# Small rank products of the middle pairs: three float32r matmuls for one fp32 matmul, and one block split moved to the front of its lists

## The chip, the cores and the metric

The kernel runs on one core of one Trainium2 chip. The metric is the device time of one execution in microseconds: 426.42 us, the median of three runs (425.97 to 426.63). Engines: TensorE (PE, its weight loads are listed apart as PEld), VectorE (DVE), ScalarE (ACT), GpSimd (POOL), and SyncE (SP), which issues nearly all DMAs.

## The reference, cut to what matters

```python
def _L0_cond_ref(x, embedding, ...):            # x [64, 64, 1024], embedding [64, 128]
    h = gelu(embedding @ W0 + b0); h = gelu(h @ W1 + b1)
    att = softmax(h @ W2 + b2)                   # [64, 8]
    agg_w = einsum('bk,koi->boi', att, weight[..., 0])   # a 64x64 matrix per batch
    return einsum('boi,bih->boh', agg_w, x) + (att @ bias_k)[:, :, None]

def _L0_ffn_ref(x, weight, bias, lora_A, lora_B, lora_start_indices):
    y = einsum('bsd,od->bso', x, weight) + bias  # weight [1024, 1024]
    ...                                          # A, Bw: adapter of the batch, rank 16
    lo = einsum('bsr,bor->bso', einsum('bsd,brd->bsr', x, A), Bw)
    return y + where(use_lora, lo, 0)

out = x + _L0_ffn_ref(_L0_cond_ref(x, cond_128, ...), ...)
```

## The kernel before

The 64 batches of 64 rows make 32 tiles of 128 rows, and two tiles make a pair: 16 pairs, numbered from 0. The kernel multiplies x by the feed-forward weights first and mixes the channels afterwards. The weights have 1024 columns and 48 more for the low-rank factors A, 1072 in all.

**Products.** Pairs 0 and 1 are done plainly (`plain`). From pair 2 on, a pair's product is done with seven half-size products, P1 to P7, on sums of blocks of x and of weights. A value is kept as two float32r parts, high and low (`_hi`, `_lo`), and a product adds hi*hi, hi*lo and lo*hi. ScalarE rounds the high part (`left_high`, `z_high`, `blk_high`), and VectorE subtracts it from the value for the low part (`left_low`, `z_low`, `blk_low`). A product is 24 matmuls of 268 columns. VectorE adds the products up to four quadrants: 11 and 12 belong to tile 0 of the pair, 21 and 22 to tile 1. They too are split, into z_hi and z_lo.

**Mixing.** `mix_z(q, i, h)` multiplies half h of tile i by the block of mixing matrices, three matmuls of 512 columns with blk_hi, blk_lo, z_hi and z_lo and a fourth (L1313) that adds the low-rank part and the biases from t_parts and b_sel. `add_x` (L976) adds x.

**The small rank product.** The last 48 columns of quadrants 12 and 22 are x times the factors A. `p_chain` on VectorE (L946 to L952) picks the batch's adapter and writes p_sel, 96 columns for each tile. `mix_p(q, i)` (L1285) multiplies p_sel, as 96 weights a row, by the tile's mixing block blk_f, 128 moving columns, in fp32. The profile has two loads and two matmul records for each of these. The result, in t_ps or spare_ps, is split into t_parts by `t_high` and `t_low`.

**What sets the order.** Every engine has a list written out by hand, and engines wait for each other's semaphores. `all_pairs` (L343) writes a `body(q)` once for pair 2, once as a hardware loop over pairs 3 to 14, and once for pair 15. In the loop a semaphore's target is worked out in a register, which the lists below show as ISA or REGISTER_ALU rows, some of which carry a wait. In body q TensorE runs P1, then the two rank products of pair q-1, tile 1 first (L1393), then P2, P6, P7, P5, P3 and P4 with the mixing of pair q-1 between them. The splits of pair q-1's mixing block for tile 1, `blk_high(q - 1, 1)` (L824) and `blk_low(q - 1, 1)` (L1151), stand in body q behind those of quadrants 21 and 22. SP reloads blk_f for pair q (`reload_blk`, L528) once the rank products and block splits of pair q-1 are done.

Of the kernel before, what the change touches and what calls it, by code (L numbers as in the profile page):

```python
# [12 lines left out]
P = 128  # L13
# [77 lines left out]
def adaln_ffn(nc, x, x_t, cond_pack, b2, mixw, bias_k, wa, up_b, b_rows, w_rows, a_rows, starts, consts, out):  # L91
# [14 lines left out]
    with ctx:  # L106
        def sb(name, shape, dt=F32):
            return ctx.enter_context(nc.sbuf_tensor(name, shape, dt))
# [12 lines left out]
        def sem(name):  # L121
            return ctx.enter_context(nc.semaphore(name))
# [54 lines left out]
        p_own = sb("p_own", [P, NLORA, RANK])  # L177
        p_sum = sb("p_sum", [P, RANK])

        b_cols = sb("b_cols", [P, WN, LR])  # L180
        b_red = sb("b_red", [P, WN, NLORA])
        ws_col = sb("ws_col", [P, NCASE, WN])
        ws_hi = sb("ws_hi", [NCASE * WN, P], F32R)
# [140 lines left out]
        p_owned = sem("p_owned")  # L324
        p_summed = sem("p_summed")
        p_ready = [sem(f"p_ready{i}") for i in range(2)]
        t_mixed = sem("t_mixed")
        t_hi_ready = sem("t_hi_ready")
        t_lo_ready = sem("t_lo_ready")
# [10 lines left out]
        def is_pair(q, n):  # L340
            return isinstance(q, int) and q == n
# [23 lines left out]
        def tile_by(q, i):  # L365

            return q * 2 + (2 - i)

        def blk_by(q, i):

            return q * 2 + (i + 1)
# [249 lines left out]
        def _(act):  # L621
# [47 lines left out]
            def z12_high(q):  # L669
                act.wait_ge(c12_made, q)  # L670
                act.wait_ge(half_done, half_by(q - 1, 0, 1))
                z_high("12", u[:, 0, :, :])
# [6 lines left out]
            def z21_high(q):  # L679
                act.wait_ge(c21_made, q * NPART)  # L680
                act.wait_ge(half_done, half_by(q - 1, 1, 1))
                z_high("21", u[:, 2, :, :])
# [6 lines left out]
            def blk_high(q, i):  # L689
# [4 lines left out]
                    act.wait_ge(blk_in[i], q * 16 * SLOTS)  # L694
                act.activation(blk_hi[:, i, :], blk_f[:, i, :], ACT.Copy).then_inc(blk_hi_ready, 1)

            def t_high(q, i):
                act.wait_ge(t_mixed, tile_by(q, i))
                act.activation(t_parts[0:MISC, i, :], tile_ps[i][0:MISC, 0:P], ACT.Copy).then_inc(t_hi_ready, 1)
# [117 lines left out]

            def body(q):
                more = not is_pair(q, LAST)
                z21_high(q - 1)  # L820
                if not is_pair(q, PLAIN_PAIRS):
                    left_high(q, "A22", (q - 1, "P4"))
                z22_high(q - 1)
                blk_high(q - 1, 1)  # L824
                if not is_pair(q, PLAIN_PAIRS):
                    copy_p1(q)
                    for i in (1, 0):
                        t_high(q - 1, i)
                left_high(q, "S1", (q, "P1"))
                left_high(q, "S4", (q, "P2"))  # L830
                z11_high(q)
                if more:
                    left_high(q + 1, "S3", (q, "P7"))
                    left_high(q + 1, "A11", (q, "P5"))
                    blk_high(q, 0)
                    left_high(q + 1, "A12", (q, "P3"))
                    z12_high(q)
                    left_high(q + 1, "S2", (q, "P6"))
                else:
                    blk_high(q, 0)  # L840
                    z22_high(q)
                    blk_high(q, 1)
                    t_high(q, 1)
                    z12_high(q)
                    t_high(q, 0)
                    act.wait_ge(half_done, half_by(q - 1, 1, 1))
                    for n in range(NPART):
                        z21_high_last(n)
# [4 lines left out]
        def _(dve):  # L853
# [90 lines left out]
            def p_chain(q, i, order, source):  # L944

                dve.tensor_tensor(p_own[:], source.rearrange("p (a r) -> p a r", a=NLORA),  # L946
                                  row_masks[:, q * 2 + i, :].unsqueeze(2).to_broadcast([P, NLORA, RANK]),
                                  ALU.mult).then_inc(p_owned, 1)
                dve.wait_ge(p_owned, q * 2 + (order + 1))
                dve.reduce_sum(p_sum[:], p_own[:].rearrange("p a r -> p r a"), AX_X).then_inc(p_summed, 1)  # L950
                dve.wait_ge(p_summed, q * 2 + (order + 1))
                dve.tensor_tensor(p_sel[:, i, :].rearrange("p (g r) -> p g r", r=RANK),  # L952
                                  p_sum[:].unsqueeze(1).to_broadcast([P, GROUPS * SLOTS, RANK]),
                                  const["slots"].unsqueeze(2).to_broadcast([P, GROUPS * SLOTS, RANK]),
                                  ALU.mult).then_inc(p_ready[i], 1)

            def blk_low(q, i):
                dve.wait_ge(blk_hi_ready, blk_by(q, i))
# [156 lines left out]
            def body(q):  # L1115
                more = not is_pair(q, LAST)
                if is_pair(q, PLAIN_PAIRS):
                    z_low(1, "21", u[:, 2, :, :])
                    z_low(1, "22", c22_raw[:])
                    blk_low(1, 1)  # L1120
                    left_low(q, "S1")
                    left_low(q, "S4")
                    make_u2(q)
                    left_sum(q + 1, "S1")
                    left_sum(q + 1, "S3")
                    make_u3(q)
                    add_x(1, 0, 0)
                    z_low(q, "11", u[:, 1, :, :])
                    add_x(1, 0, 1)
                    left_low(q + 1, "S3")  # L1130
                    make_u4(q)
                    make_c22(q)
                    p_22(q)
                    add_x(1, 1, 0)
                    left_low(q + 1, "A11")
                    left_sum(q + 1, "S2")
                    blk_low(q, 0)
                    make_c12(q)
                    p_12(q)
                    make_c21(q, 0)  # L1140
                    left_low(q + 1, "A12")
                    make_c21(q, 1)
                    z_low(q, "12", u[:, 0, :, :])
                    left_low(q + 1, "S2")
                    left_sum(q + 1, "S4")
                    add_x(1, 1, 1)
                    return
                z_low(q - 1, "21", u[:, 2, :, :])
                left_low(q, "A22")
                z_low(q - 1, "22", c22_raw[:])  # L1150
                blk_low(q - 1, 1)  # L1151
                for i in (1, 0):
                    t_low(q - 1, i)
                left_low(q, "S1")
                make_c11(q)
                left_low(q, "S4")
                add_x(q - 1, 0, 0)
                if more:
                    left_sum(q + 1, "S1")
                    left_sum(q + 1, "S3")  # L1160
                make_u2(q)
                add_x(q - 1, 0, 1)
                z_low(q, "11", u[:, 1, :, :])
                if not more:
                    blk_low(q, 0)
                make_u3(q)
                if more:
                    left_low(q + 1, "S3")
                add_x(q - 1, 1, 0)
                if not more:  # L1170
                    add_x(q - 1, 1, 1)
                make_u4(q)
                make_c22(q)
                p_22(q)
                if more:
                    left_low(q + 1, "A11")
                    blk_low(q, 0)
                    left_sum(q + 1, "S2")
                else:
                    z_low(q, "22", c22_raw[:])  # L1180
                    blk_low(q, 1)
                make_c12(q)
                p_12(q)
                if more:
                    make_c21(q, 0)
                    left_low(q + 1, "A12")
                    make_c21(q, 1)
                    z_low(q, "12", u[:, 0, :, :])
                    left_low(q + 1, "S2")
                    left_sum(q + 1, "S4")  # L1190
                    add_x(q - 1, 1, 1)
                else:
                    z_low(q, "12", u[:, 0, :, :])
                    for i in (1, 0):
                        t_low(q, i)
                    make_c21(q, 0)
                    z21_low_last(0)
                    make_c21(q, 1)
                    z21_low_last(1)
                    for h in range(NH):  # L1200
                        add_x(q, 0, h)
                    for h in range(NH):
                        add_x(q, 1, h, group_x[:, h, :])
# [4 lines left out]
        def _(pe):  # L1208
# [62 lines left out]
            def products(q, *names):  # L1271
                for name in names:
                    for part in range(NPART):
                        product(q, name, part)

            def mix_p(q, i):
                pe.wait_ge(p_ready[i], q + 1)
# [94 lines left out]
            def body(q):  # L1372
# [17 lines left out]
                    products(q, "P4")  # L1390
                    return
                for i in (1, 0):
                    mix_p(q - 1, i)  # L1393
                products(q, "P2")
                mix_z(q - 1, 0, 0)
                products(q, "P6")
# [72 lines left out]
```

## Time and profile before

| | us |
|---|---|
| median of three runs | 426.42 (425.97 to 426.63) |
| the profiled execution | 426.37 |
| its span, first to last instruction | 424.5 |
| TensorE matmuls, busy | 420.1 (99%) |
| TensorE weight loads, busy | 406.0 (96%) |
| VectorE, busy | 318.9 (75%) |
| ScalarE, busy | 159.8 (38%) |
| idle of VectorE before make_u4 (L924), for TensorE | 25.5 in 13 waits |

Busy time is the time of the records, and TensorE's overlap: a matmul's record is longer than the distance to the next one. What a matmul costs in a row of matmuls is read from the starts. A weight load is a record of its own and runs beside the matmul ahead of it.

### The profile page before, as it was taken

To read this page: it belongs to the slowest core of one execution; us is meant where nothing else is said; L and a number is where in the kernel's file an instruction comes from. 1 tells how busy PE (TensorE), PEld (TensorE's weight loads), DVE (VectorE), ACT (ScalarE), POOL (GpSimd) and SP (SyncE) were. 2 spreads that over 40 slices of the span, in tenths; PEclk is the share of its full clock that TensorE was granted. 3 is DMA by queue.
4 is the path that set the end of the run, shared out by engine and by line. 5 is a ranking of instruction groups with operands and counts; after the bars stand their busy time and mean duration, and the time that the engine had idled before them with its cause. 6 is when DMAs were issued, how large, how long until landed. Compare 5 with 4: busy or idle time off the path is not lost.

```text
span 424.5 us, 9786 instructions
## 1 busy us (share of the span) xinstructions
PE 420.1 (99%) x3176; PEld 406.0 (96%) x3176; DVE 318.9 (75%) x607; ACT 159.8 (38%) x305; POOL 4.0 (1%) x16
## 2 busy tenths in 40 slices
PE   9999999999999999999999999999999999999996
PEld 9999998999999999999999999999999999999995
DVE  3698967987776868767696776869677685967666
ACT  4778883342331414233141422414132241413311
POOL 2001000000000000000000000000000000000000
PEclk9999999999999999999999999999999999999999
DMA  7997846848464363845536374563637546364455
GB/s 259 315 307 170 294 138 220 269 141 240 145 186 147 118 206 108 238 144 173 160 110 196 125 239 143 160 173 109 188 134 221 160 137 187 111 191 138 145 177 203
DMA packets 37504, 76.69 MB, mean 181 GB/s; under 512 B 14808, under 2 KB 17020, under 8 KB 37488
## 3 DMA queue, kind: packets, MB, share of 16 engines
q1 hardware_dynamic: 37200, 75.93, 57.8%
q10 hardware_dynamic: 288, 0.55, 0.4%
q8 instruction: 9, 0.15, 0.2%
q14 instruction: 7, 0.06, 0.0%
HBM read 57.69 MB, written 18.77 MB: 180 GB/s over the span
## 4 chain that ended last, share of the span: by engine, by line
PE 99%; DVE 0%; issue 0%; DVEq 0%
PE group_a L1267 39%; PE group_x L1267 29%; PE out_ps L1306 10%; PE group_x L1240 6%; PE group_a L1240 6%; PE out_ps L1313 3%; PE spare_ps L1211 2%; PE t_ps L1285 1%; PE spare_ps L1285 1%; PE spare_ps L1330 0%; PE out_ps L1330 0%; PE group_x L1306 0%; DVE xo L976 0%; PE group_x L1313 0%; PE t_ps L1319 0%; PE out_ps L1365 0%
## 5 line engine op out<-in xcount | busy, mean ns | idle before, releaser
L1267 PE MATMUL group_a<-wa_hi,xs 128*128 128x268 f32 x896 | 175.7, 287 | 0.0
L1267 PEld LDWEIGHTS group_a<-wa_hi,xs 128*128 128x128 f32 x896 | 143.4, 188 | 1.8
L1267 PE MATMUL group_x<-wa_hi,xs 128*128 128x268 f32 x672 | 132.4, 287 | 0.0
L1267 PE MATMUL group_a<-wa_lo,xs 128*128 128x268 f32 x448 | 128.2, 286 | 0.0
L1267 PEld LDWEIGHTS group_x<-wa_hi,xs 128*128 128x128 f32 x672 | 107.5, 188 | 0.7
L648 ACT ACTIVATE xs<-raw 128x512 fp32r<-128x512 f32 x84 | 52.5, 626 | 121.9 <-PE group_x L1267 80.9
L1267 PE MATMUL group_x<-wa_lo,xs 128*128 128x268 f32 x336 | 96.2, 286 | 0.0
L1267 PEld LDWEIGHTS group_a<-wa_lo,xs 128*128 128x128 f32 x448 | 84.5, 189 | 1.7
L656 ACT ACTIVATE z_hi<-u 128x536 fp32r<-128x536 f32 x44 | 28.6, 653 | 94.7 <-PE out_ps L1313 83.0
L1267 PEld LDWEIGHTS group_x<-wa_lo,xs 128*128 128x128 f32 x336 | 63.3, 188 | 0.7
L901 DVE TENSOR_TENSOR xs<-raw,xs 128x512 fp32r<-128x512 f32 x84 | 57.7, 688 | 2.2 <-ACT xs L648 2.1
L976 DVE TENSOR_TENSOR xo<-out_ps,xo 128x512 f32<-128x512 f32 x62 | 42.3, 686 | 4.5 <-PE out_ps L1313 3.6
L942 DVE TENSOR_TENSOR z_lo<-u,z_hi 128x536 fp32r<-128x536 f32 x44 | 31.2, 710 | 0.0
L924 DVE TENSOR_TENSOR u<-group_a,u 128x536 f32<-128x536 f32 x14 | 10.0, 717 | 25.5 <-PE group_a L1267 25.5
L1240 PE MATMUL group_x<-wa_hi,xs 128*128 128x268 f32 x144 | 25.8, 292 | 0.0
L1240 PE MATMUL group_a<-wa_hi,xs 128*128 128x268 f32 x144 | 25.3, 288 | 0.0
L1306 PE MATMUL out_ps<-z_hi,blk_hi 128*128 128x512 f32 x62 | 24.6, 396 | 0.0
L1306 PE MATMUL out_ps<-z_lo,blk_hi 128*128 128x512 f32 x62 | 24.5, 395 | 0.0
L1306 PE MATMUL out_ps<-z_hi,blk_lo 128*128 128x512 f32 x62 | 24.5, 395 | 0.0
L1313 PE MATMUL out_ps<-b_sel,t_parts 104*128 104x512 f32 x62 | 24.5, 395 | 0.0
L919 DVE TENSOR_TENSOR u<-group_x,u 128x536 f32<-128x536 f32 x14 | 10.0, 717 | 17.9 <-PE group_x L1267 17.9
L1240 PEld LDWEIGHTS group_x<-wa_hi,xs 128*128 128x128 f32 x144 | 21.4, 188 | 0.4 <-issue 0.2
(141 smaller groups left out, 464.8 us busy)
## 6 DMA issues: line engine op xcount, KB each, us to landing
xo<-in_x SPq DMA_DIRECT2D x32, 512.0 KB, 4.1
out<-xo SPq DMA_DIRECT2D x30, 512.0 KB, 2.7
b_sel<-up_scratch SPq DMA_DIRECT2D x64, 192.0 KB
raw<-in_x_t SPq DMA_DIRECT2D x36, 256.0 KB, 4.4
raw<-in_x_t SPq DMA_DIRECT2D x14, 512.0 KB, 5.4
wn_sb<-in_w_rows SPq DMA_DIRECT2D x8, 512.0 KB, 7.5
w_raw<-in_wa SPq DMA_DIRECT2D x6, 536.0 KB, 9.7
mix_scratch<-mix SPq DMA_DIRECT2D x1, 1024.0 KB, 6.4
```

What stands on the lines that cost most here:

```text
L648: act.activation(xs[:, PLACE[name], 0, :], left_raw(name), ACT.Copy).then_inc(xs_hi_ready[name], 1)
L656: act.activation(quad(z_hi, name), source, ACT.Copy).then_inc(z_hi_ready[name], 1)
L901: dve.tensor_tensor(xs[:, place, 1, :], left_raw(name), xs[:, place, 0, :].bitcast(F32), ALU.subtract).then_inc(xs_lo_ready[name], 1)
L919: dve.tensor_tensor(u[:, 2, :, :], acc_x, u[:, 0, :, :], ALU.add).then_inc(u3_made, 1)
L924: dve.tensor_tensor(u[:, 0, :, :], acc_a, u[:, 0, :, :], ALU.add).then_inc(u4_made, 1)
L942: dve.tensor_tensor(quad(z_lo, name), source, quad(z_hi, name).bitcast(F32), ALU.subtract).then_inc(z_lo_ready[name], 1)
L976: dve.tensor_tensor(xo[:, i, HALVES[h]], out_ps[h][:] if result is None else result, xo[:, i, HALVES[h]], ALU.add).then_inc(half_added, 1)
L1211: pe.matmul(spare_ps[:, 0:P], idle[:], idle[:], start=True, stop=True)
L1240: mm = pe.matmul(group[:, part, 0:PART], xs[:, place, x_part, own], w_part[:, c, cols], start=(j == 0 and c == 0 and k == 0), stop=(j == 1 ...
L1267: mm = pe.matmul(group[:, part, 0:PART], xs[:, place, x_part, own], w_part[:, c, cols], start=(c == 0 and k == 0), stop=(c == HK - 1 and k ...
L1306: pe.matmul(result, blk[:, i, :], z[:, i, HALVES[h]], start=k == 0, stop=False)
L1313: pe.matmul(result, t_parts[0:UP_ROWS, i, :], b_sel[0:UP_ROWS, i, HALVES[h]], start=False, stop=True).then_inc(half_done, 1)
```

## The change

The rank products of pairs 2 to 14, which are done in the bodies of pairs 3 to 15, go from one fp32 matmul to three float32r matmuls (`mix_p_split`): p_hi with blk_hi, p_hi with blk_lo, p_lo with blk_hi. p_hi and p_lo are new: ScalarE's `p_high` and VectorE's `p_low` split p_sel, once for each tile, in the body of the pair itself. They lie over b_cols, which is needed only at the start. The rank products of pairs 0, 1 and 15 stay fp32. Since a rank product now needs blk_lo, the split of tile 1's block moves to the front of the lists of ScalarE and VectorE in the bodies of pairs 3 to 15.

```diff
+        b_place = slab("b_slab", WN * LR * 4)
+        b_cols = at("b_cols", [P, WN, LR], b_place)
+
+        p_hi = at("p_hi", [P, 2, MISC], b_place, F32R)
+        p_lo = at("p_lo", [P, 2, MISC], b_place + 2 * MISC * 4, F32R)
...
+            def p_high(q, i):
+                act.wait_ge(p_ready[i], q + 1)
+                if is_pair(q, PLAIN_PAIRS):
+                    act.wait_ge(b_red_ready, 1)
+                else:
+                    act.wait_ge(t_mixed, tile_by(q - 1, i))
+                act.activation(p_hi[:, i, :], p_sel[:, i, :], ACT.Copy).then_inc(p_hi_ready, 1)
...
+                if not is_pair(q, PLAIN_PAIRS):
+                    blk_high(q - 1, 1)
                 z21_high(q - 1)
...
                 z22_high(q - 1)
-                blk_high(q - 1, 1)
+                if is_pair(q, PLAIN_PAIRS):
+                    blk_high(1, 1)
...
                     blk_high(q, 0)
+                    p_high(q, 1)
                     left_high(q + 1, "A12", (q, "P3"))
                     z12_high(q)
+                    p_high(q, 0)
                     left_high(q + 1, "S2", (q, "P6"))
...
+            def p_low(q, i):
+                dve.wait_ge(p_hi_ready, p_by(q, i))
+                dve.tensor_tensor(p_lo[:, i, :], p_sel[:, i, :], p_hi[:, i, :].bitcast(F32), ALU.subtract).then_inc(p_lo_ready, 1)
...
+                blk_low(q - 1, 1)
                 z_low(q - 1, "21", u[:, 2, :, :])
                 left_low(q, "A22")
                 z_low(q - 1, "22", c22_raw[:])
-                blk_low(q - 1, 1)
...
                     make_c21(q, 0)
+                    p_low(q, 1)
                     left_low(q + 1, "A12")
                     make_c21(q, 1)
                     z_low(q, "12", u[:, 0, :, :])
+                    p_low(q, 0)
                     left_low(q + 1, "S2")
...
+            def mix_p_split(q, i):
+
+                pe.wait_ge(p_lo_ready, p_by(q, i))
+                pe.wait_ge(blk_lo_ready, blk_by(q, i))
+                pe.wait_ge(t_lo_ready, tile_by(q - 1, i))
+                for k, (p_part, blk) in enumerate(((p_hi, blk_hi), (p_hi, blk_lo), (p_lo, blk_hi))):
+                    mm = pe.matmul(tile_ps[i][0:MISC, 0:P], p_part[:, i, :], blk[:, i, :], start=k == 0, stop=k == 2)
+                mm.then_inc(t_mixed, 1)
...
                 for i in (1, 0):
-                    mix_p(q - 1, i)
+                    mix_p_split(q - 1, i)
                 products(q, "P2")
```

On TensorE, in the loop over pairs 3 to 14, this stands between P1 (group_a) and P2 (group_x) before; spare_ps is the result of tile 1, t_ps that of tile 0:

```order
L1283 ISA [waits p_ready1]
L1284 ISA [waits blk_in1]
L1285 MATMUL spare_ps<-blk_f,p_sel 96x128 [waits t_lo_ready]
L1284 REGISTER_ALU [waits blk_in0,p_ready0]
L1285 MATMUL t_ps<-blk_f,p_sel 96x128 [waits t_lo_ready]
L1267 MATMUL group_x<-wa_hi,xs 128x268 [waits c12_made,xs_lo_A12]
```

And in the changed kernel:

```order
L1309 ISA
L1310 REGISTER_ALU [waits p_lo_ready]
L1311 ISA [waits blk_lo_ready]
L1313 MATMUL spare_ps<-blk_hi,p_hi 96x128 [waits t_lo_ready]
L1313 MATMUL spare_ps<-blk_lo,p_hi 96x128
L1313 MATMUL spare_ps<-blk_hi,p_lo 96x128
L1309 REGISTER_ALU
L1310 REGISTER_ALU [waits p_lo_ready]
L1311 REGISTER_ALU [waits blk_lo_ready]
L1313 MATMUL t_ps<-blk_hi,p_hi 96x128 [waits t_lo_ready]
L1313 MATMUL t_ps<-blk_lo,p_hi 96x128
L1313 MATMUL t_ps<-blk_hi,p_lo 96x128
```

Two matmuls (two records each) became six, the waits for blk_f and p_sel became waits for blk_lo and p_lo, and each tile has three register rows ahead of it.

On VectorE, the end of the loop's body, the branch, and the front of the next pass (pair 15's, which has the loop's front). xs from raw is left_low of S2 ahead of the branch and of A22 behind it, xo is add_x. Before:

```order
L942 TENSOR_TENSOR z_lo<-u,z_hi 128x536 [waits z_hi_12]
L901 TENSOR_TENSOR xs<-raw,xs 128x512 [waits xs_hi_S2]
L894 REGISTER_ALU
L896 TENSOR_TENSOR raw<-raw 128x512 [waits xs_lo_A12,s_made]
L975 REGISTER_ALU [waits x_in1]
L976 TENSOR_TENSOR xo<-out_ps,xo 128x512 [waits half_done]
L346 REGISTER_ALU
L346 COMPARE_AND_BRANCH
L942 TENSOR_TENSOR z_lo<-u,z_hi 128x536 [waits z_hi_21]
L901 TENSOR_TENSOR xs<-raw,xs 128x512 [waits xs_hi_A22]
L942 TENSOR_TENSOR z_lo<-c_raw,z_hi 128x536 [waits z_hi_22]
L959 TENSOR_TENSOR blk_lo<-blk_f,blk_hi 128x128 [waits blk_hi_ready]
```

In the changed kernel, from the same z_lo on:

```order
L965 TENSOR_TENSOR z_lo<-u,z_hi 128x536 [waits z_hi_12]
L981 REGISTER_ALU
L982 TENSOR_TENSOR p_lo<-p_sel,p_hi 128x96 [waits p_hi_ready]
L924 TENSOR_TENSOR xs<-raw,xs 128x512 [waits xs_hi_S2]
L917 REGISTER_ALU
L919 TENSOR_TENSOR raw<-raw 128x512 [waits xs_lo_A12,s_made]
L1002 REGISTER_ALU [waits x_in1]
L1003 TENSOR_TENSOR xo<-out_ps,xo 128x512 [waits half_done]
L352 REGISTER_ALU
L352 COMPARE_AND_BRANCH
L986 TENSOR_TENSOR blk_lo<-blk_f,blk_hi 128x128 [waits blk_hi_ready]
L965 TENSOR_TENSOR z_lo<-u,z_hi 128x536 [waits z_hi_21]
```

blk_lo moved from behind the splits of 21, A22 and 22 to ahead of them, and p_lo of tile 0 came in ahead of S2; p_lo of tile 1 stands a few rows earlier, ahead of A12.

## Rows read from the trace of the kernel before

**Rows 1.** Page, parts 1 and 2: busy us of each engine; granted clock by slice.
```profile
PE 420.1 (99%) x3176; PEld 406.0 (96%) x3176; DVE 318.9 (75%) x607; ACT 159.8 (38%) x305; POOL 4.0 (1%) x16
...
PEclk9999999999999999999999999999999999999999
```

**Rows 2.** Waits of TensorE, all of them: who for whom, us, times, longest.
```profile
PE spare_ps L1211 <- DVE idle L854: 1.1, 1, 1.1
```

**Rows 3.** Chain in order of time: start us, us, engine, tile, line, count.
```profile
142.22 2.97 PE group_a L1267 x24
145.62 2.96 PE group_x L1267 x24
148.58 0.70 PE out_ps L1306 x3
149.51 2.98 PE group_a L1267 x24
```

**Rows 4.** Timeline, TensorE between P1 and P2: start, us (xN: merged).
```profile
144.90 0.29 PEld L1285 LDWEIGHTS spare_ps<-blk_f,p_sel 128*96 128x96 f32 x2
145.02 0.38 PE L1285 MATMUL spare_ps<-blk_f,p_sel 128*96 128x128 f32 x2
...
145.46 0.19 PEld L1267 LDWEIGHTS group_x<-wa_lo,xs 128*128 128x128 f32 x1
```

**Rows 5.** Timeline, TensorE around the 64-column matmuls of line 1341.
```profile
11.83 0.31 PEld L1341 LDWEIGHTS t_ps<-cond_all 128*128 128x128 f32 x2
11.95 0.33 PE L1341 MATMUL t_ps<-cond_all 128*128 128x64 f32 x2
12.06 0.19 PEld L1240 LDWEIGHTS group_x<-wa_hi,xs 128*128 128x128 f32 x1
...
12.17 0.19 PEld L1240 LDWEIGHTS group_x<-wa_lo,xs 128*128 128x128 f32 x1
```

**Rows 6.** Timeline, the last rank product (pair 15, tile 0).
```profile
414.94 0.26 DVE L952 TENSOR_TENSOR p_sel<-p_sum,const_all 128x96 f32<-128x96 f32 x1
...
415.25 0.24 PEld L1285 LDWEIGHTS t_ps<-blk_f,p_sel 128*96 128x96 f32 x2
...
415.44 0.19 PEld L1267 LDWEIGHTS group_a<-wa_hi,xs 128*128 128x128 f32 x1
```

**Rows 7.** Timeline, VectorE, pairs 5 and 6; in brackets its idle time and releaser.
```profile
121.12 0.29 DVE L959 TENSOR_TENSOR blk_lo<-blk_f,blk_hi 128x128 fp32r<-128x128 f32 x1
...
135.40 0.72 DVE L924 TENSOR_TENSOR u<-group_a,u 128x536 f32<-128x536 f32 x1 [1.94 <-PE group_a L1267]
...
140.32 0.26 DVE L952 TENSOR_TENSOR p_sel<-p_sum,const_all 128x96 f32<-128x96 f32 x1
140.49 0.43 DVE L938 TENSOR_TENSOR u<-group_a,u 128x268 f32<-128x268 f32 x1
...
144.21 0.71 DVE L942 TENSOR_TENSOR z_lo<-u,z_hi 128x536 fp32r<-128x536 f32 x1
...
146.07 0.29 DVE L959 TENSOR_TENSOR blk_lo<-blk_f,blk_hi 128x128 fp32r<-128x128 f32 x1
...
148.62 0.72 DVE L908 TENSOR_TENSOR u<-group_x,u 128x536 f32<-128x536 f32 x1 [1.16 <-PE group_x L1267]
```

**Rows 8.** Timeline, a mix_z that waits for an add_x.
```profile
70.37 0.69 DVE L976 TENSOR_TENSOR xo<-out_ps,xo 128x512 f32<-128x512 f32 x1 [2.32 <-PE out_ps L1313]
...
71.18 0.19 PEld L1306 LDWEIGHTS out_ps<-z_hi,blk_hi 128*128 128x128 f32 x1 [0.42 <-issue]
```

**Rows 9.** Timeline, ScalarE, where the new operations come in.
```profile
138.36 0.63 ACT L648 ACTIVATE xs<-raw 128x512 fp32r<-128x512 f32 x1 [2.13 <-PE group_x L1267]
139.73 0.65 ACT L656 ACTIVATE z_hi<-u 128x536 fp32r<-128x536 f32 x1 [0.74 <-DVE u L934]
...
143.87 0.29 ACT L695 ACTIVATE blk_hi<-blk_f 128x128 fp32r<-128x128 f32 x1
```

**Rows 10.** Timeline, SP's issues of the block loads.
```profile
127.71 2.50 SPq L414 DMA_DIRECT2D blk_f<-mix_scratch  x4
```

More of the change, by code:

```diff
@@ L178, in adaln_ffn @@
         p_sum = sb("p_sum", [P, RANK])
-        b_cols = sb("b_cols", [P, WN, LR])
+        b_place = slab("b_slab", WN * LR * 4)
+        b_cols = at("b_cols", [P, WN, LR], b_place)
+        p_hi = at("p_hi", [P, 2, MISC], b_place, F32R)
+        p_lo = at("p_lo", [P, 2, MISC], b_place + 2 * MISC * 4, F32R)
         b_red = sb("b_red", [P, WN, NLORA])
@@ L326, in adaln_ffn @@
         p_ready = [sem(f"p_ready{i}") for i in range(2)]
+        p_hi_ready = sem("p_hi_ready")
+        p_lo_ready = sem("p_lo_ready")
         t_mixed = sem("t_mixed")
@@ L367, in tile_by, with p_by @@
             return q * 2 + (2 - i)
+        def p_by(q, i):
+            return q * 2 + (2 - i - 2 * PLAIN_PAIRS)
         def blk_by(q, i):
@@ L1185, in body @@
                     make_c21(q, 0)
+                    p_low(q, 1)
                     left_low(q + 1, "A12")
@@ L1188, in body @@
                     z_low(q, "12", u[:, 0, :, :])
+                    p_low(q, 0)
                     left_low(q + 1, "S2")
```

## The prediction

> **What bounds the kernel now.** I read the page first, then TensorE's waits, then the chain in order of time, then single stretches of the timeline. The page has TensorE busy for 99% of the span and its clock at the upper of its two levels in every slice [rows 1]; the only time it waits for another engine is 1.1 us at the start [rows 2]. So a time is saved or lost only where TensorE's own work gets shorter or longer, or where a new wait reaches it. The chain shows the place of the change. In pair 6 product P1 begins at 142.22 and lasts 2.97, P2 begins at 145.62 [rows 3]: between them lie the two small rank products, 145.62 - 145.19 = 0.43 us. The single rows give the same: the first fp32 pass opens at 145.02, and the second weight load of P2, which starts when P2's first matmul does, at 145.46 [rows 4], so 0.44 us for the two tiles. Each tile has two records, and four of 0.11 us make that. This is the stretch that the change rewrites, in the 13 bodies of pairs 3 to 15 (26 of the 32 rank products; those of pairs 0, 1 and 15 stay fp32).
>
> **The change part by part.** *Six matmuls for two.* Each tile now needs three float32r matmuls of 128 columns behind three loads of 96 weights, instead of two passes of fp32. Two things can limit them: the stream of moving columns and the loads.
>
> The stream: 24 matmuls of 268 columns take 2.96 us, 0.1233 each, and four of 512 take 149.51 - 148.58 = 0.93, 0.2325 each [rows 3]. That is 0.000448 us for a column and 0.003 fixed, so 128 columns stream in about 0.06 us. No row has a float32r matmul narrower than 268, so this is an extrapolation.
>
> The loads: where a matmul is short, the next one follows at the pace of the weights. At 11.95 two matmuls of 64 columns run behind loads of 128 weights [rows 5]. The load that follows each of them starts when that matmul really starts, at 11.95, 12.06 and 12.17: 0.11 us apart, although 64 columns, in two passes, would need only half of the 0.11 of [rows 4]. A load does not begin before the matmul in front of it has begun, so one load, not two, is hidden beside a matmul. The last of these loads (12.06 to 12.17) is a float32r one, so it has the same pace. For 96 weights there is one bare row: the load at 415.25 came late, and the next tile's load at 415.44 starts with the second matmul, 0.11 after the first pass began: that pass began at 415.33, 0.08 after its load [rows 6]. In proportion to 0.11 for 128 weights, 96 need 0.0825. This is longer than 0.06, so I take 0.0825 for a matmul.
>
> The six: the first load hides beside P1's last matmul (0.12 long). Then five steps of 0.0825, and the last step is P2's first load of 128 weights, 0.11: 0.41 + 0.11 = 0.52 us against 0.44. That is +0.08 a pair, 13 pairs: **+1.0 us**. The change replaces four passes of 0.11 by six steps that are bound by loads. The ends: if the loads cost nothing, 6 x 0.06 = 0.36, -0.07 to -0.08 a pair, -1.0 us; if a narrow float32r matmul cost as much as a whole fp32 one, 6 x 0.22 = 1.32, +0.88 a pair, +11.4 us.
>
> The row shows 0.08 us for 96 weights [rows 6]. The Trainium skill, "TensorE: Matmul & The Clock Gate", section "LDWEIGHTS (loading the stationary operand)", puts a load at its columns over 1.2 GHz, 80 ns for 96; the trace agrees. By its section "Back-to-back issue gap" an isolated gap is N/2.4 + 2.5 ns, 56 ns for 128 columns, by which the six would take 0.33 us and the kernel would gain 0.1 x 13 = 1.3 us; but the same section gives about 81 ns for a stream of load and matmul pairs of 128 columns, by which it loses, and the rows side with the second.
>
> *A new wait.* Before, the rank product of tile 1 needed blk_f and p_sel, both early. Now it needs blk_lo of tile 1, which in the old order was made after it, at 146.07 [rows 7]. The change moves it to the front of VectorE's list. It cannot start sooner than the work before it in VectorE's queue: the list has no idle time between 135.40, where it waits for P5, and that place, apart from its own small chain. The old front of the list, z_lo of quadrant 21, started at 144.21 [rows 7]. Two p_low are added in between, 128x96 each; p_sel has this size, and its successor starts 0.17 later (140.32 to 140.49). So blk_lo starts at 144.21 + 0.34 = 144.55 and ends 0.29 later [rows 7], at 144.84. TensorE would like to load at 144.90 and to multiply at 145.02 [rows 4].
>
> How long after the release does a load start? p_sel ended at 415.20 and the load came at 415.25, 0.05 [rows 6]; add_x ended at 71.06 and the load came at 71.18, 0.12 [rows 8]. In the first case the wait that came last stood on the load itself; the second, a mix_z, has three waits of its own (blk_lo, z_lo, half_added) ahead of its load. The new matmul has three too, and its wait for blk_lo stands on a register step ahead of the load, so I take 0.12: the load comes at 144.96, its matmul 0.08 later at 145.04, a stall of 0.02. Behind the waiting step queue tile 0's three register steps, which until then ran far ahead of the matmuls and now cannot. No row shows what such a step takes. From below it is nothing; from above I give each the 0.12 of [rows 8]: 0.36 us against 0.25 that tile 1's three matmuls cover, a stall of 0.11. By the nearest row I take the upper end, 0.02 + 0.11 = 0.13 a pair, 13 pairs: **+1.7 us**. The ends: 0, and, if each p_low takes its recorded 0.26 instead of 0.17 [rows 6], another 0.18 a pair, together +4.0 us.
>
> *What is hidden.* The two p_high on ScalarE, about 0.3 each like blk_hi at 143.87, come where it stood idle 2.13 and 0.74 us [rows 9]; p_hi of tile 0 delays S2's high part by some 0.5 us, but VectorE comes to that only after A12, the second half of c21, z_lo of 12 and p_low, over 1.5 us later. ScalarE's blk_high has the wait that z21_high had, and stands ahead of it. VectorE's 0.34 us end in its idle time of 1.16 before the next sum of P2 [rows 7]; were that cover gone, make_c11 would be 0.34 late, and P6 (2.97 us) still stands between it and P7, which waits for it. SP's queue keeps its order: the block loads that wait for blk_lo and t_mixed went out at 127.71 [rows 10], 6 us after that blk_lo began at 121.12 [rows 7]. The two tiles over b_cols wait only in pair 2, for a reduction long done.
>
> **The sum.** 426.37 us of the profiled execution (424.5 of span, 1.87 around it) + 1.0 + 1.7 = 429.1; the median of the runs shown is 426.42, 0.05 more: **429.2 us**. A measurement of this kernel can tell 0.2%, 0.85 us, from no change.
>
> **The rivals.**
> - *Pace alone* (0.22): the load pace holds, but the new wait stays covered, since blk_lo at 144.84 is ahead of 145.02: +1.0, 427.5. For it: nothing in the rows shows a register step at all. Against: 0.18 us of margin is about one release and one load.
> - *Loads hidden* (0.10), the other side: float32r loads of 96 weights run under the matmul before, and the stream's 0.06 sets the pace. For it: in P1 and P2 every load hides. Against: there a matmul lasts 0.12 and a load 0.11. It decides if the step between the new matmuls is under 0.066, (0.44 - 0.11) / 5. Price -1.0: 425.4, provided that the wait is covered too.
> - *VectorE late* (0.12): blk_lo ends at 145.0 or after, and the stall is 0.3 a pair: 426.4 + 1.0 + 4.0 = 431.4. For it: the added chain leaves under 0.2 us. Against: the pace of 0.17 is seen in every pair.
> - *Narrow matmuls cost more* (0.05): float32r under 268 columns at the price of fp32: 437.8. For it: no row excludes it. Against: the two widths seen lie on one line with almost nothing fixed.
>
> **How the numbers follow.** My forecast has 0.5, between 428.3 and 430.1; 0.01 is left over for faster. The range from 427.0 to 431.5 holds it, most of the pace alone and most of the late VectorE; outside are the hidden loads, the narrow price and the edges. Faster by over 0.2% (under 425.57): half of the hidden loads, 0.06. Within 0.2% (to 427.27): the other half and the lower part of the pace alone, 0.10. Slower: 0.84.
>
> **What would show it.** In the profile after: loads of the new matmuls 0.08 us apart, not 0.06 or 0.11; P2's second load 0.5 to 0.7 us after the first new matmul opened (0.44 before); a late first load in tile 1 or tile 0; blk_lo ending near 144.8 on this pair's scale, 0.2 before P1 ends; a pair 0.1 to 0.3 us longer. I am wrong about the wait if no load of the new line is late, and about the pace if the steps are shorter than 0.066.

## The result and the profile after

The changed kernel takes **429.27 us** (median of six runs, 428.94 to 429.83), the kernel before, run beside it, 426.27 (six runs, 425.83 to 426.63). The ratio is 1.0072, 95% interval 1.0061 to 1.0083: 3.0 us slower, beyond the 0.2% that can be told. The forecast was 429.2, for two reasons priced at 1.0 and 1.7 us: 2.7 us on a kernel before of 426.4, where 3.0 on 426.3 were measured. The traces show both, but the second in other places than I had put it. The profiled execution took 429.19 us, its span is 427.4, 2.9 more than before.

The page after, busy us of each engine and the granted clock, against [rows 1]:

```profile
PE 422.5 (99%) x3202; PEld 407.8 (95%) x3202; DVE 323.3 (76%) x633; ACT 167.5 (39%) x331; POOL 4.0 (1%) x16
...
PEclk9999999999999999999999999999999999999999
```

VectorE and ScalarE have 26 operations more each (the two splits in 13 pairs). TensorE has 26 records more, and the clock is at its upper level throughout, so nothing here comes from the clock.

TensorE's waits after, all of them (who for whom, us in total, times, longest), against [rows 2]:

```profile
PE spare_ps L1242 <- DVE idle L877: 1.1, 1, 1.1
PE spare_ps L1313 <- DVE blk_lo L986: 0.5, 1, 0.5
```

There is one new wait, on blk_lo, and it occurs once, not in 13 pairs. To find the rest I went to the single rows. VectorE and TensorE around the rank products in the body that the forecast calls pair 6, from the timeline (start us, us; these rows lie 0.93 later than those of [rows 4]). Counted from the loop's first pass, pair 3, this is the body of pair 5, with the rank products of pair 4; it is called body 5 from here on.

```profile
145.49 0.28 DVE L986 TENSOR_TENSOR blk_lo<-blk_f,blk_hi 128x128 fp32r<-128x128 f32 x1
...
145.83 0.29 PE L1298 MATMUL group_a<-wa_hi,xs 128*128 128x268 f32 x1
145.91 0.16 PEld L1313 LDWEIGHTS spare_ps<-blk_hi,p_hi 128*96 128x96 f32 x1
145.95 0.26 PE L1313 MATMUL spare_ps<-blk_hi,p_hi 128*96 128x128 f32 x1
146.00 0.16 PEld L1313 LDWEIGHTS spare_ps<-blk_lo,p_hi 128*96 128x96 f32 x1
...
146.08 0.17 PEld L1313 LDWEIGHTS spare_ps<-blk_hi,p_lo 128*96 128x96 f32 x1
...
146.22 0.16 PEld L1313 LDWEIGHTS t_ps<-blk_hi,p_hi 128*96 128x96 f32 x1
...
146.39 0.17 PEld L1313 LDWEIGHTS t_ps<-blk_hi,p_lo 128*96 128x96 f32 x1
...
146.47 0.19 PEld L1298 LDWEIGHTS group_x<-wa_hi,xs 128*128 128x128 f32 x1
...
146.58 0.19 PEld L1298 LDWEIGHTS group_x<-wa_lo,xs 128*128 128x128 f32 x1
```

Read the starts of the loads. From 146.00 to 146.08, from 146.30 (left out here) to 146.39 and on to 146.47 they are 0.08 to 0.09 apart: the pace. P1's last matmul starts at 145.83, but the first new load, which should start with it, comes at 145.91, 0.14 after blk_lo ended (145.77); the second load shows that the first matmul really began at 146.00, 0.05 after its modelled 145.95.
I measured that stretch, from the end of P1 to P2's second weight load, in all 13 bodies. Before it is 0.441 in each. After:

| body | stretch, us | more than before | of it pace | of it wait and steps |
|---|---|---|---|---|
| 3 | 1.376 | 0.935 | 0.10 | 0.84 |
| 4 to 14 | 0.615 to 0.651, mean 0.628 | 0.187 x 11 = 2.06 | 1.08 | 0.98 |
| 15 | 0.536 | 0.095 | 0.10 | 0.00 |
| sum | | 3.09 | 1.27 | 1.82 |

The split into the two columns uses 0.098 for a pair's pace, which experiment 1 measures. The sum lies close to the 2.9 of the spans and the 3.0 of the medians; in the profiled runs body 3's P1 also begins its last matmul 0.15 sooner after the change (94.85, before 95.00), and 3.09 - 0.15 is 2.94.

Body 3 is where the one listed wait lies. VectorE and TensorE there, timeline after:

```profile
92.22 0.44 DVE L961 TENSOR_TENSOR u<-group_a,u 128x268 f32<-128x268 f32 x1 [0.28 <-PE group_a L1298]
...
94.85 0.29 PE L1298 MATMUL group_a<-wa_hi,xs 128*128 128x268 f32 x1
...
95.18 0.28 DVE L986 TENSOR_TENSOR blk_lo<-blk_f,blk_hi 128x128 fp32r<-128x128 f32 x1
...
95.60 0.16 PEld L1313 LDWEIGHTS spare_ps<-blk_hi,p_hi 128*96 128x96 f32 x1 [0.68 <-issue]
...
95.99 0.16 PEld L1313 LDWEIGHTS t_ps<-blk_hi,p_hi 128*96 128x96 f32 x1
```

From 92.22 on VectorE has work without a gap and reaches blk_lo at 95.18. P1's last matmul starts at 94.85 and, by the distance of such matmuls in [rows 3], is done at 94.97. blk_lo ends at 95.46, 0.49 after that instead of 0.18 before. The row's [0.68 <-issue] is the same wait: the releaser was not matched on this row, but the view of waits names it. Tile 0's load comes 0.39 behind tile 1's here, 0.14 more than three steps of the pace. The chain before says why body 3 differs:

```profile
89.37 5.92 PE group_a L1267 x48
```

In body 2 no mixing stands between P4 and P1 of the next body: 48 product matmuls run in one piece, where ahead of body 5's P1 the chain has a mixing of 0.93 us (141.29 to 142.22). TensorE therefore comes to this rank product some 0.8 us earlier, measured by VectorE's list: before the change the old front of that list starts 0.03 after P1's end in body 3, and 0.80 to 0.81 before it in each of bodies 4 to 15.

### The profile page after: what moved, and what is told of

It reads as the page before. It is cut to its first block, busy times and chain, and to the rows that moved or that the text cites. A ratio compares the mean times of both kernels' runs of the same rounds, so it can differ in the third digit from the quotient of the medians.

```text
span 427.4 us, 9940 instructions
## 1 busy us (share of the span) xinstructions
PE 422.5 (99%) x3202; PEld 407.8 (95%) x3202; DVE 323.3 (76%) x633; ACT 167.5 (39%) x331; POOL 4.0 (1%) x16
## 4 chain that ended last, share of the span: by engine, by line
PE 98%; DVE 1%; issue 0%; DVEq 0%
PE group_a L1298 38%; PE group_x L1298 29%; PE out_ps L1346 10%; PE group_x L1271 6%; PE group_a L1271 6%; PE out_ps L1353 3%; PE spare_ps L1242 2%; PE t_ps L1313 1%; PE spare_ps L1313 1%; PE spare_ps L1370 0%; PE out_ps L1370 0%; PE group_x L1346 0%; DVE xo L1003 0%; PE t_ps L1325 0%; DVE z_lo L965 0%
```

## The experiments

Ratios are against the kernel before, run on the same chip beside each one. Diffs are against the changed kernel unless said.

**1. The split made a body earlier.** `blk_high` and `blk_low` of tile 1 go to the end of the body of the pair itself, so that nothing is late; the three matmuls stay.

```diff
-                if not is_pair(q, PLAIN_PAIRS):
-                    blk_high(q - 1, 1)
...
                     left_high(q + 1, "S2", (q, "P6"))
+                    blk_high(q, 1)
...
-                blk_low(q - 1, 1)
...
                     z_low(q, "12", u[:, 0, :, :])
+                    blk_low(q, 1)
                     p_low(q, 0)
```

> The split of tile 1's block goes one step further ahead, to the end of the body before (behind z_lo of 12), some 1.9 us before TensorE needs it; in pair 3 too. Theory (pace of the weight loads, and a late blk_lo with the register steps behind it): only the pace is left, 13 pairs of +0.083: 426.3 + 1.1 = 427.4 us, and no late load in the trace. Rival (the wait costs nothing, all of the +3.0 us lies in the six matmuls and the helpers): 429.3 us as the changed kernel.

Measured: 427.54 (427.23 to 428.02), ratio 1.0031 (1.0020 to 1.0042). TensorE in body 5, timeline:

```profile
144.67 0.17 PEld L1313 LDWEIGHTS spare_ps<-blk_hi,p_hi 128*96 128x96 f32 x1
144.80 0.16 PEld L1313 LDWEIGHTS spare_ps<-blk_lo,p_hi 128*96 128x96 f32 x1
144.88 0.16 PEld L1313 LDWEIGHTS spare_ps<-blk_hi,p_lo 128*96 128x96 f32 x1
144.97 0.17 PEld L1313 LDWEIGHTS t_ps<-blk_hi,p_hi 128*96 128x96 f32 x1
...
145.33 0.19 PEld L1298 LDWEIGHTS group_x<-wa_lo,xs 128*128 128x128 f32 x1
```

The first load starts with P1's last matmul, and tile 0's keeps the pace. Each of the 13 stretches is 0.538 to 0.540, 0.098 more than before; 13 of them are 1.27 us, and the medians differ by 1.3. That is the pace by itself. The other 1.7 us went with the late split. Of the versions with the whole three matmuls this is the fastest, and it is still slower than the kernel before.

**2. The late split, without the steps behind it.** blk_lo is made where the changed kernel makes it, but the waits are gathered ahead of tile 1, blk_lo's last and, in the loop, on the load itself; tile 0 has none left.

```diff
-                pe.wait_ge(p_lo_ready, p_by(q, i))
-                pe.wait_ge(blk_lo_ready, blk_by(q, i))
-                pe.wait_ge(t_lo_ready, tile_by(q - 1, i))
+                if i == 1:
+                    pe.wait_ge(t_lo_ready, tile_by(q - 1, 0))
+                    pe.wait_ge(p_lo_ready, p_by(q, 0))
+                    pe.wait_ge(blk_lo_ready, blk_by(q, 1))
```

> The changed kernel with blk_lo as late as there, but the waits of both tiles are put together ahead of tile 1, blk_lo last, so that it stands on the load itself, and tile 0 has no wait and no register step. Theory (register steps behind the late wait): the loop's eleven passes lose their stalls of 0.10, 11 x 0.10 = 1.1 us, and pair 3 keeps its 0.85: 428.1 us. Rival (it is the lateness of blk_lo alone, steps cost nothing): 429.3 us.

Measured: 427.93 (427.70 to 428.10), ratio 1.0036 (1.0022 to 1.0049). VectorE and TensorE in body 5, timeline:

```profile
145.13 0.28 DVE L986 TENSOR_TENSOR blk_lo<-blk_f,blk_hi 128x128 fp32r<-128x128 f32 x1
...
145.47 0.29 PE L1298 MATMUL group_a<-wa_hi,xs 128*128 128x268 f32 x1
145.47 0.17 PEld L1314 LDWEIGHTS spare_ps<-blk_hi,p_hi 128*96 128x96 f32 x1
...
145.60 0.16 PEld L1314 LDWEIGHTS spare_ps<-blk_lo,p_hi 128*96 128x96 f32 x1
...
145.77 0.17 PEld L1314 LDWEIGHTS t_ps<-blk_hi,p_hi 128*96 128x96 f32 x1
...
146.13 0.19 PEld L1298 LDWEIGHTS group_x<-wa_lo,xs 128*128 128x128 f32 x1
```

blk_lo still ends only 0.18 before P1 does, yet the load follows it after 0.06 instead of 0.14, in time for P1's last matmul, and tile 0 is not late. The 0.06 is set by that matmul, with which the load starts; where the load stood waiting, in body 3, it came 0.05 after blk_lo (timeline):

```profile
95.07 0.28 DVE L986 TENSOR_TENSOR blk_lo<-blk_f,blk_hi 128x128 fp32r<-128x128 f32 x1
...
95.41 0.16 PEld L1314 LDWEIGHTS spare_ps<-blk_hi,p_hi 128*96 128x96 f32 x1 [0.60 <-DVE blk_lo L986]
```

The stretches of the loop from body 4 on are 0.538 to 0.540 again, as in experiment 1. So in the loop it was not the time of blk_lo alone that cost, but the steps between the release and the load and those queued behind it. The edit takes both away at once; it doesn't part them. The rows of body 5 above do, in part: of the 0.09 lost there, tile 0's late load is 0.05 to 0.06. Body 15 is written out, with fixed targets in place of registers, and loses little in either kernel. Timeline of the changed kernel there:

```profile
396.76 0.28 DVE L986 TENSOR_TENSOR blk_lo<-blk_f,blk_hi 128x128 fp32r<-128x128 f32 x1
...
397.10 0.29 PE L1298 MATMUL group_a<-wa_hi,xs 128*128 128x268 f32 x1
397.11 0.16 PEld L1313 LDWEIGHTS spare_ps<-blk_hi,p_hi 128*96 128x96 f32 x1
```

blk_lo ends at 397.04, the load comes 0.07 later, with P1's last matmul, and the stretch is 0.536. In experiment 2 the same place reads:

```profile
395.60 0.28 DVE L986 TENSOR_TENSOR blk_lo<-blk_f,blk_hi 128x128 fp32r<-128x128 f32 x1
...
395.99 0.16 PEld L1314 LDWEIGHTS spare_ps<-blk_hi,p_hi 128*96 128x96 f32 x1
```

Here the wait for blk_lo stands on a semaphore step of its own ahead of the load, without a register, and the load still comes 0.11 to 0.12 after the release (395.88), with a stretch of 0.549. So a step with a wait between release and load has a price even with a fixed target, 0.07 in one body and 0.11 to 0.12 in the other. Why the two differ was not tested.

The wait in body 3 is untouched by this edit (view of waits):

```profile
PE spare_ps L1314 <- DVE blk_lo L986: 0.4, 1, 0.4
```

Its stretch is 1.155, 0.62 more than the pace gives. That one is real lateness of VectorE. Of the 0.84 that body 3 loses in the changed kernel the other 0.22 went with the steps.

**3. Half the columns.** On top of experiment 1 the new matmuls stream 64 columns. The kernel leaves out the other half of these rank products.

```diff
-                    mm = pe.matmul(tile_ps[i][0:MISC, 0:P], p_part[:, i, :], blk[:, i, :], ...)
+                    mm = pe.matmul(tile_ps[i][0:MISC, 0:P // 2], p_part[:, i, :], blk[:, i, 0:P // 2], ...)
```

> The early split, and each of the new matmuls streams 64 columns in place of 128: the other half of the rank product is left out in pairs 2 to 14. Theory (loads of 96 weights set the pace): nothing changes against the early split, 427.4 us. Rival (the stream of columns sets it): 6 x 0.03 less a pair, 13 pairs, -2.3 us: 425.1 us.

Measured: 427.32 (427.18 to 428.47), ratio 1.0028 (1.0018 to 1.0038). Loads in body 5, timeline:

```profile
144.88 0.16 PEld L1313 LDWEIGHTS spare_ps<-blk_lo,p_hi 128*96 128x96 f32 x1
144.96 0.16 PEld L1313 LDWEIGHTS spare_ps<-blk_hi,p_lo 128*96 128x96 f32 x1
145.04 0.17 PEld L1313 LDWEIGHTS t_ps<-blk_hi,p_hi 128*96 128x96 f32 x1
```

The steps are 0.08 as before, with half the columns. The stream doesn't set the pace.

**4. 128 weights in place of 96.** On top of experiment 1 each load reads 128 columns of p_hi or p_lo, 32 of them the other tile's; the result has 32 rows that nobody reads. Two waits that go with this, left out below, are moved to tile 0's part.

```diff
...
-                    mm = pe.matmul(tile_ps[i][0:MISC, 0:P], p_part[:, i, :], blk[:, i, :], ...)
+                    wide = p_part[:].rearrange("p t c -> p (t c)")[:, i * (2 * MISC - P):i * (2 * MISC - P) + P]
+                    mm = pe.matmul(tile_ps[i][:, 0:P], wide, blk[:, i, :], ...)
```

> The early split, and each of the new matmuls loads 128 weights in place of 96, some of them of the other tile; the 32 rows more go nowhere. Theory (loads set the pace, 0.11 for 128): five steps of 0.0275 more a pair, 13 pairs, +1.8 us against the early split: 429.2 us. Rival (the stream sets it): 427.4 us, no change.

Measured: 429.09 (428.85 to 429.67), ratio 1.0070 (1.0056 to 1.0084). Loads in body 5, timeline:

```profile
145.05 0.19 PEld L1314 LDWEIGHTS spare_ps<-blk_lo,p_hi 128*128 128x128 f32 x1
145.16 0.19 PEld L1314 LDWEIGHTS spare_ps<-blk_hi,p_lo 128*128 128x128 f32 x1
```

The step is 0.11 now, the stretch 0.671 to 0.673. The pace goes with the weights: for 96 it is 0.081 to 0.085, for 128 0.108 to 0.112. The Trainium skill, "TensorE: Matmul & The Clock Gate", section "LDWEIGHTS (loading the stationary operand)", gives a load its columns over 1.2 GHz, 80 and 107 ns; both steps agree within 5 ns.

**5. The split at its old place.** The three matmuls, with blk_high and blk_low of tile 1 behind the splits of quadrant 22, as before the change. ScalarE's part of the edit is left out below.

```diff
...
-                blk_low(q - 1, 1)
                 z_low(q - 1, "21", u[:, 2, :, :])
                 left_low(q, "A22")
                 z_low(q - 1, "22", c22_raw[:])
+                blk_low(q - 1, 1)
```

> The three matmuls with the block split of tile 1 left at its old place, behind the splits of 21, A22 and 22. Theory (TensorE waits for blk_lo): by the old order it ends 1.7 us after P1 does, so the pair waits some 1.9 and loses 2.1 with the pace and the steps, 13 pairs: 426.3 + 27 = 453 us. Rival (the wait is hidden): 427 to 429 us.

Measured: 458.16 (457.68 to 459.62), ratio 1.0747 (1.0731 to 1.0763), 5 us over what was expected. TensorE's waits for the rank products:

```profile
PE spare_ps L1310 <- DVE blk_lo L983: 20.6, 12, 2.3
PE spare_ps L1310 <- issue: 1.6, 1, 1.6
```

I read the second line as the thirteenth wait, with its releaser unmatched: 22.2 us in 13 pairs, 1.7 each. The move of the split to the front is what makes the change bearable. Where the other 5 us lie shows in the clock, stretches from body 5 on (us, then busy us and count of PE, PEld, DVE, ACT, POOL, then granted clock, DMA share, GB/s; the first two rows are a whole body each):

```profile
124.30:151.30 27.00, 25.34 (x191) 24.40 (x190) 19.51 (x40) 8.72 (x18) 0.00 (x0) 1.00 0.46 150
151.30:179.80 28.50, 26.84 (x191) 25.94 (x190) 19.50 (x40) 8.72 (x18) 0.00 (x0) 0.94 0.45 142
153.00:154.00 1.00, 0.93 (x8) 0.94 (x9) 0.12 (x1) 0.37 (x2) 0.00 (x0) 0.87 0.95 184
154.00:155.00 1.00, 1.00 (x6) 1.00 (x6) 0.83 (x3) 0.69 (x2) 0.00 (x0) 0.50 0.60 53
...
156.00:157.00 1.00, 1.00 (x6) 1.00 (x6) 0.00 (x0) 0.00 (x0) 0.00 (x0) 0.50 1.02 408
157.00:158.00 1.00, 1.00 (x10) 1.00 (x9) 0.00 (x0) 0.00 (x0) 0.00 (x0) 0.93 1.01 414
```

The same 191 matmuls take 1.5 us longer in the second body, and in it the clock stands at 0.50, the lower of its two levels, for some 3 us. Ahead of that TensorE had waited 1.66 us for blk_lo. Over the span the mean clock is 0.985, against 0.999 before: 0.014 x 457.8 = 6.4 us, an estimate. The profiled run took 459.62, the longest of the four; the other three have 0.989, by the same estimate some 4.6 us. The waits themselves came out as expected: the 13 stretches together are 27.6 us longer than before (27 were expected), the span 33.3, so that 5.7 lie outside the stretches.

**6. The helpers alone.** All of the change but the matmuls: p_hi and p_lo are made, the split stands at the front, and the rank products are fp32 as before.

```diff
-                    mix_p_split(q - 1, i)
+                    mix_p(q - 1, i)
```

> All of the change but the three matmuls: p_high, p_low and the moved split are there, the rank products stay fp32 as before. Theory (all of the loss is on TensorE): 426.3 us, no change from before. Rival (ScalarE's and VectorE's added work, 52 instructions, delays something that TensorE needs): up to 429.3 us, the changed kernel's time.

Measured: 426.25 (425.84 to 426.61), ratio 0.9998 (0.9989 to 1.0007). The stretch is 0.441, as before. VectorE and TensorE in body 5, timeline:

```profile
144.19 0.28 DVE L986 TENSOR_TENSOR blk_lo<-blk_f,blk_hi 128x128 fp32r<-128x128 f32 x1
...
144.54 0.29 PEld L1325 LDWEIGHTS spare_ps<-blk_f,p_sel 128*96 128x96 f32 x2
...
145.10 0.19 PEld L1298 LDWEIGHTS group_x<-wa_lo,xs 128*128 128x128 f32 x1
```

blk_lo stands as late against P1's end as in the changed kernel, and no rank product waits for it. The 52 added operations cost nothing that this measurement can tell.

No version that I ran beats the kernel before. One that streams blk_hi and blk_lo as one operand of 256 columns, two loads a tile in place of three, was not tried; the two halves of its result would then have to be added.

## Why the prediction was right, and where it was not

**The pace: right, a little small.** The step was forecast at 0.0825 from the bare row of [rows 6] and is 0.081 to 0.085. The forecast gave +0.08 a pair and 1.0 us; experiment 1 measures 0.098 and 1.3. Of the missing 0.017 (0.098 against 0.5225 - 0.441) the longer steps explain 5 x 0.0015 = 0.008; most of the other 0.009 is in the forecast's subtraction, whose 0.441 begins at P1's end and whose 0.5225 at the first new matmul. From the second load, which starts when the first matmul does, it is 0.436 before and 0.532 in experiment 1, 0.096 apart, where the forecast's steps would give 0.5225 - 0.436 = 0.087. Experiments 3 and 4 show the reason that was given, loads and not columns.

**The wait in the loop: the right mechanism, sized too high.** The forecast placed the end of blk_lo 0.18 before P1's end; it is 0.178. The release to the load was taken as 0.12 and is 0.14. The first load was to cost 0.02 and costs 0.05; tile 0's register steps were to cost 0.11, the upper bound, and cost 0.05 to 0.06. Some 0.01 of the first part is there in experiment 1 too, so that the loss is 0.09 in body 5 and in the mean of bodies 4 to 14, where 0.13 was forecast. The term that was too big is the 0.12 for each of tile 0's steps: they are 0.08 to 0.09 apart. The forecast says that no row shows what such a step takes. The sequencer's records of the kernel before do: in the same body L1283's step starts at 142.82 and L1284's at 142.92. Three of 0.10, against the 0.25 of tile 1's matmuls, would have given 0.05. Experiment 2 takes the steps away and the loss goes, with blk_lo as late as ever.

**The 13 pairs: wrong.** The step that failed is "0.02 + 0.11 = 0.13 a pair, 13 pairs". It multiplies one body by 13. Bodies 3 and 15 are not like body 5: 15 has no register steps and loses nothing, and 3 has VectorE late by 0.49 and loses 0.84, 0.62 by the lateness and 0.22 by the steps. The wait terms came to 0.98 + 0.84 = 1.82 against 1.7, so the total agrees by luck: an overestimate in the loop and a missed first body cancel. That 429.27 lies within 0.1 of the forecast is luck too, since the change cost 0.3 more than forecast and the kernel before ran 0.15 faster beside it. What made body 3 different could be read before: the chain's x48 at 89.37 shown above, and in the timeline of before the first rank product and the old front of VectorE's list there,

```profile
95.13 0.38 PE L1285 MATMUL spare_ps<-blk_f,p_sel 128*96 128x128 f32 x2
95.16 0.71 DVE L942 TENSOR_TENSOR z_lo<-u,z_hi 128x536 fp32r<-128x536 f32 x1
```

which starts 0.03 after P1's end at 95.13, where in body 5 [rows 7] it starts 0.81 before P1's end at 145.02. With one p_low ahead of it (0.17; the other falls into an idle time before that) and the split itself (0.29) it gives blk_lo at 95.6, half a microsecond late.

**What was to be hidden: right.** Experiment 6 shows no cost. ScalarE's new operations came into idle time, after the profile's groups by form (count, then busy us and mean ns, then idle time ahead and what ended it):

```profile
L713 ACT ACTIVATE p_hi<-p_sel 128x96 fp32r<-128x96 f32 x26 | 7.4, 283 | 20.5 <-DVE p_sel L975 20.4
...
L982 DVE TENSOR_TENSOR p_lo<-p_sel,p_hi 128x96 fp32r<-128x96 f32 x26 | 6.5, 250 | 0.0
```

**The rivals.** *Pace alone* is what experiment 1 built, 427.5 forecast and 427.54 measured; for the change itself it fell to the late loads. *Loads hidden* needed a step under 0.066; it is 0.083. *VectorE late* described body 3 and no other: it had a stall of 0.3 in every pair, and there was one of 0.84. *Narrow matmuls cost more* wanted steps of 0.22 and is excluded by the same rows.

## What to carry to other kernels

The short matmuls here cost their weight loads, 0.083 us for 96 columns of weights and 0.11 for 128: count loads and their columns before trading one long operation for several short ones. When a wait is moved onto a hardware loop's tight place, look at the instructions between the release and the load and at those queued behind it, and put the wait that comes last on the load itself. And price the first and the last pass of a loop by their own rows, since a product of one pass with the count can be right for the wrong reason.

## What I had not expected of the hardware

A step between a release and a load costs. With a register step that carries the wait, the load came 0.14 us after the release in every pass of the loop, in the changed kernel and in experiment 5. With the wait on the load itself it came after 0.05 (experiment 2, body 3), and with a semaphore step and a fixed target after 0.07 or 0.11 to 0.12 (body 15). And in experiment 5 TensorE waited 1.7 us in a body and was busy for the other 25, and behind some of these waits and not behind others the clock came down to its lower level, in no other version here: the page's line reads 8 instead of 9 in four of 40 slices.

```profile
PEclk9999999989999899999999989999999999989999
```

What decides which of the bodies it hits, the runs do not show.
